# Expert rows packed in blocks of 128 instead of 256, with an expert number for each half of a double tile

## The diff under test

Each expert's rows are rounded up to blocks of 128 rows instead of 256. A tile is still two such blocks, gathered, turned, split and scattered as before, but its two halves may now belong to two experts, so that there is an expert number for each half and TensorE reads two at a tile's start. The bound on the number of tiles falls from 71 to 68. The first layer's matmuls are made for each half with that half's weights, over 128 columns in place of 256, so there are 96 of them in a tile in place of 48. The second layer has as many matmuls as before, with the weights of the half's expert. The routing stage's tables of counts and of expert numbers go by blocks of 128.

```diff
 MT = 256
 SUB = MT // P
-NT = (TOPK * N + E * (MT - 1)) // MT
+NT = ((TOPK * N + E * (P - 1)) // P + SUB - 1) // SUB
 ST = NT * SUB
...
-    etab = sb("etab", [P, NT], I32)
+    etab = sb("etab", [P, ST], I32)
...
-        over = sr("over", [P, E, CAP // MT])
+        over = sr("over", [P, E, CAP // P])
...
-        passed, e_of = sr("passed", [P, NT, E]), sr("e_of", [P, NT])
+        passed, e_of = sr("passed", [P, ST, E]), sr("e_of", [P, ST])
...
-            then(dve.scalar_tensor_tensor(out=slot_f[:, :], in0=tbase[:, :], scalar=float(MT), in1=rank[:, :], op0=ALU.mult, op1=ALU.add))
+            then(dve.scalar_tensor_tensor(out=slot_f[:, :], in0=tbase[:, :], scalar=float(P), in1=rank[:, :], op0=ALU.mult, op1=ALU.add))
...
             for half in range(2):
                 f = 2 * c + half
-                for ci in range(DC):
-                    for w, a in ((0, 0), (0, 1), (1, 0)):
-                        i = pe.matmul(ps_h[:, c % 2, half * MT:(half + 1) * MT], weights(v, w, ci * F + f * P, P), xT[:, b, a, ci],
-                                      start=(ci == 0 and w == 0 and a == 0), stop=(ci == DC - 1 and w == 1))
+                for s in range(SUB):
+                    lo, hi = s * P, (s + 1) * P
+                    for ci in range(DC):
+                        for w, a in ((0, 0), (0, 1), (1, 0)):
+                            i = pe.matmul(ps_h[:, c % 2, half * MT + lo:half * MT + hi], weights(v[s], w, ci * F + f * P, P), xT[:, b, a, ci, lo:hi],
+                                          start=(ci == 0 and w == 0 and a == 0), stop=(ci == DC - 1 and w == 1))
             i.then_inc(h_ps, 1)
...
-                        i = pe.matmul(ps_y[:, b, s, 0:D], h_hl[:, c % HR, a, half * MT + s * P:half * MT + (s + 1) * P], weights(v, w, at, D),
+                        i = pe.matmul(ps_y[:, b, s, 0:D], h_hl[:, c % HR, a, half * MT + s * P:half * MT + (s + 1) * P], weights(v[s], w, at, D),
...
-        def expert_of(t):
-
-            return pe.value_load(etab[0:1, t:t + 1] if isinstance(t, int) else etab[0:1, bass.ds(t, 1)], min_val=0, max_val=E - 1)
+        def experts_of(t):
+
+            return [pe.value_load(etab[0:1, SUB * t + s:SUB * t + s + 1], min_val=0, max_val=E - 1) for s in range(SUB)]
...
         for t in range(NT):
-            before, v = v, expert_of(t)
+            before, v = v, experts_of(t)
             run(t, t % 2, v, before)
```

More of the change, by code:

```diff
@@ L64 @@
 C_CNT = C_PB + ST + SPARE
-C_LT8 = C_CNT + CAP // MT
+C_LT8 = C_CNT + CAP // P
 C_TILE = C_LT8 + E * E
-C_COL = C_TILE + NT
+C_COL = C_TILE + ST
 C_COLR = C_COL + TOPK * B
@@ L1113, in _ @@
             dve.wait_ge(cnt_ps, 1)
-            then(dve.tensor_tensor(over[:, :, :], ps_cnt[:, 0:E].unsqueeze(2).to_broadcast([P, E, CAP // MT]),
-                                   cst[:, C_CNT:C_CNT + CAP // MT].unsqueeze(1).to_broadcast([P, E, CAP // MT]), ALU.is_gt))
+            then(dve.tensor_tensor(over[:, :, :], ps_cnt[:, 0:E].unsqueeze(2).to_broadcast([P, E, CAP // P]),
+                                   cst[:, C_CNT:C_CNT + CAP // P].unsqueeze(1).to_broadcast([P, E, CAP // P]), ALU.is_gt))
             then(dve.tensor_reduce(ntile[:, :], over[:, :, :], AX, ALU.add))
@@ L1163, in _ @@
                     hot(NB * q + j, j)
-            then(dve.tensor_tensor(passed[:, :, :], cst[:, C_TILE:C_TILE + NT].unsqueeze(2).to_broadcast([P, NT, E]),
-                                   last[:, :].unsqueeze(1).to_broadcast([P, NT, E]), ALU.is_ge))
+            then(dve.tensor_tensor(passed[:, :, :], cst[:, C_TILE:C_TILE + ST].unsqueeze(2).to_broadcast([P, ST, E]),
+                                   last[:, :].unsqueeze(1).to_broadcast([P, ST, E]), ALU.is_ge))
             dve.memset(pick[:, ST:ST + SPARE, :], 0.0)
@@ L1461, in pack_constants @@
     c[:, C_PB:C_PB + ST + SPARE] = N + (np.arange(ST + SPARE)[None] % SUB) * P + p[:, None]
-    c[:, C_CNT:C_CNT + CAP // MT] = np.arange(CAP // MT)[None] * MT
+    c[:, C_CNT:C_CNT + CAP // P] = np.arange(CAP // P)[None] * P
     c[:, C_LT8:C_LT8 + E * E] = (np.arange(E)[:, None] > np.arange(E)[None]).reshape(1, E * E)
-    c[:, C_TILE:C_TILE + NT] = np.arange(NT)[None]
+    c[:, C_TILE:C_TILE + ST] = np.arange(ST)[None]
     c[:, C_COL:C_COL + TOPK * B] = np.arange(TOPK * B)[None] - TOPK * B
```

## The computation

```python
x = x + tanh(g_xattn) * xattn(layernorm(x), ctx)        # windowed attention, 16 heads
x = x + tanh(g_ffn)   * ffn(layernorm(x))

def ffn(x):                       # N = 8192 tokens, D = 256, F = 1024, E = 8
    top_logits, top_idx = top_k(x @ w_g.T, 2)
    probs = softmax(top_logits)
    rank  = position of each (token, choice) among the rows of its expert
    valid = rank < 2560
    buf[top_idx, rank] += x * valid
    h   = square(relu(einsum('ecd,edf->ecf', buf, c_fc)))
    out = einsum('ecf,efd->ecd', h, c_proj)
    return sum over the two choices of out[top_idx, rank] * probs * valid
```

## Baseline

| | before |
|---|---|
| median of three runs | 1515.71 us (1513.03 to 1517.64) |
| the profiled execution's own time | 1517.11 us |
| its span in the trace | 1515.3 us |
| mean granted TensorE clock | 0.944 of full speed |
| TensorE products busy | 1373.4 us (91%) |
| TensorE weight loads busy | 1128.0 us (74%), overlapping the products |
| VectorE, ScalarE, GpSimd busy | 1080.1, 921.0, 719.2 us |
| chain that ended last, TensorE's first layer and second layer | 25% and 25% |

### Its profile

One profiled execution on the slowest core, in us unless ns is written; L12 is line 12 of the kernel. 1 busy time (PEld: TensorE's weight loads), 2 busy tenths in 40 slices (PEclk: granted clock), 3 DMA queues, 4 the chain that ended last, 5 costly groups with the idle time before them and its releaser, 6 DMA issues.

```text
span 1515.3 us, 44266 instructions
## 1 busy us (share of the span) xinstructions
PE 1373.4 (91%) x15839; PEld 1128.0 (74%) x15839; DVE 1080.1 (71%) x2320; ACT 921.0 (61%) x1687; POOL 719.2 (47%) x747
## 2 busy tenths in 40 slices
PE   4789889898989898658899999999999999999996
PEld 2567667676767667512798989989898989998995
DVE  5788989898989899799555555565656565656553
ACT  3677676777777775648455555555555555555553
POOL 3455555545555553300445454545555554545454
PEclk9998999999999998955899999999999999999998
DMA  4234444444444433393233333333323233333332
GB/s 163 85 115 133 125 127 120 126 123 124 127 119 127 123 96 99 118 321 130 48 48 53 50 52 52 52 52 52 51 49 54 49 53 48 54 48 53 51 53 43
DMA packets 101282, 135.15 MB, mean 89 GB/s; under 512 B 19200, under 2 KB 79776, under 8 KB 100064
## 3 DMA queue, kind: packets, MB, share of 16 engines
q1 hardware_dynamic: 73632, 93.44, 20.1%
q0 software_dynamic: 27456, 38.96, 16.2%
HBM read 72.84 MB, written 53.23 MB: 83 GB/s over the span
## 4 chain that ended last, share of the span: by engine, by line
PE 51%; issue 0%; DMA 0%; POOL 0%; ACT 0%; DVE 0%; POOLq 0%
PE pe_h L1355 25%; PE pe_y L1369 25%; PE pe_x L1337 2%; DMA rows_in<-xn_rows,idx_st 0%; POOL out_rows L1273 0%; DVE xe_T L1412 0%; ACT xe_T L1295 0%; ACT y_sb L1306 0%; POOL rows_in L1263 0%; DVE idx_st L1402 0%; POOLq L1272 0%
## 5 line engine op out<-in xcount | busy, mean ns | idle before, releaser
L1355 PE MATMUL pe_h<-xe_T,we_sb 128*128 128x256 f16 x3408 | 419.8, 273 | 1.6 <-DVE xe_T L1412 1.6
L1369 PE MATMUL pe_y<-we_sb,h_hl 128*128 x3408 | 418.1, 273 | 0.0
L1418 DVE TENSOR_TENSOR sq_sb<-r_sb 128x512 f32<-128x512 f32 x284 | 196.0, 690 | 309.0 <-ACT r_sb L1316 309.0
L1355 PEld LDWEIGHTS pe_h<-xe_T,we_sb 128*128 x3408 | 334.1, 98 | 41.3 <-issue 2.0
L1369 PEld LDWEIGHTS pe_y<-we_sb,h_hl 128*128 128x128 f16 x3408 | 333.5, 98 | 37.8
L1263 POOL DMA_INDIRECT rows_in<-xn_rows,idx_st x146 | 147.2, 1008 | 413.0 <-DVE idx_st L1402 335.2
L1273 POOL DMA_INDIRECT out_rows<-y_sb,idx_st x142 | 256.4, 1806 | 46.7 <-issue 43.1
L1316 ACT ACTIVATE r_sb<-pe_h 128x512 f32<-128x512 f32 x284 | 167.8, 591 | 147.5 <-PE pe_h L1355 147.5
L1421 DVE TENSOR_TENSOR h_hl<-sq_sb,h_hl 128x512 f16<-128x512 f32 x284 | 196.7, 693 | 11.0
L1320 ACT ACTIVATE h_hl<-r_sb 128x512 f16<-128x512 f32 x284 | 179.1, 631 | 9.1
L1306 ACT ACTIVATE y_sb<-pe_y,p_st 128x256 f32<-128x256 f32 x142 | 67.2, 474 | 186.7 <-PE pe_y L1369 177.6
(11 more groups left out here) (161 smaller groups left out, 2030.4 us busy)
## 6 DMA issues: line engine op xcount, KB each, us to landing
wp_raw<-in_w SPq DMA_DIRECT2D x64, 256.0 KB, 4.3
w_split<-wp_s SPq DMA_DIRECT2D x64, 256.0 KB, 3.4
we_sb<-w_split SPq DMA_DIRECT2D x8, 2048.0 KB, 15.0
xg<-in_x SPq DMA_DIRECT2D x16, 512.0 KB, 4.4
cg<-in_ctxT SPq DMA_DIRECT2D x16, 512.0 KB, 4.7
out_rows<-x SPq DMA_DIRECT2D x64, 128.0 KB, 2.4
xn_rows<-xn SPq DMA_DIRECT2D x64, 128.0 KB, 1.7
vw<-vw SPq DMA_DIRECT2D x32, 192.0 KB, 2.8
```

The lines of the kernel that those rows point to most:

```text
L1355: i = pe.matmul(ps_h[:, c % 2, half * MT:(half + 1) * MT], weights(v, w, ci * F + f * P, P), xT[:, b, a, ci], start=(ci == 0 and w == 0 an ...
L1369: i = pe.matmul(ps_y[:, b, s, 0:D], h_hl[:, c % HR, a, half * MT + s * P:half * MT + (s + 1) * P], weights(v, w, at, D), start=(c == 0 and ...
L1418: dve.tensor_tensor(sq_sb[:, c % 2], r_sb[:, c % 2], r_sb[:, c % 2], ALU.mult).then_inc(sq_done, 1)
```

## Timing with the edit

Slower: a run takes 14.3% more time than it did.

| | before | after |
|---|---|---|
| median | 1516.48 us (1513.03 to 1517.64) | 1733.8 us (1732.19 to 1734.1) |
| ratio, with 95% interval | | 1.1434 (1.1420 to 1.1449) |
| span of the profiled execution | 1515.3 us | 1732.3 us |
| period of a tile in the expert stage | 10.92 us | 14.62 us |

The change made the kernel 14% slower. The stage accounts for all of it: 71 x 10.92 = 775 us before and 68 x 14.62 = 994 us after, 219 us more, against 217 us measured. The period is the mean distance between the first number readings of neighbouring tiles in the trace, without the first and last few tiles.

What follows compares the result with a forecast made beforehand. TensorE was taken as the only limit of the expert stage: 71 tiles of 10.92 us, 775 us, become 68 of 11.04 us, 751 us. The net saving of 25 us gives 1490 us, range 1483 to 1530.

Steps and rivals of the forecast that it cites:

- The price of the narrow products: Expert stage, first layer: a 128-column product with its load hidden takes 53.3 + 2.5 = 55.8 ns, making the tile 11.04 us.
- the rival of a load that runs after each product: Expert stage: weight loads not hidden under products, a pair 53 + 28 = 81 ns, about 1655 us; chance 0.05.
- the 2.5 ns beyond them: First layer: time a pair carries beyond its columns, 2.5 ns over 106.7 ns for 256 columns, kept for 128 columns.
- the sum: Expert stage tile on TensorE: 96 products of 109.2 ns and four transposes of 0.44 us, 10.92 us before; 11.04 after.
- The score products: Evidence that loads hide: 29 pairs, each with a 128-column load, ran at 28 to 35 ns, not needing 98 ns.
- The second number reading: Each tile: reading may cost up to 2 us of TensorE's sequencer; 1 us bare a tile gives 1490 + 68 = 1558 us.
- the saving forecast from 68 tiles in place of 71: Expert stage: three tiles fewer, 3 x 10.92 = 32.8 us saved; net 25 us with tiles of 11.04 us.

## Looking back

### Why the prediction was wrong

The prediction was 1490 us, a gain of 25 us, in a range of 1483 to 1530. The kernel took 1733.8 us.

- **The main cause.** After the change TensorE's sequencer sets the pace of the expert stage, and not the array. A tile has 96 address instructions in place of 48, and after none of them does the sequencer's next record start sooner than 124 ns: 12.63 us. Two readings of expert numbers add 1.33 us and the semaphore waits 0.66 us, which makes the measured period of 14.62 us with hardly any standing still in it, while the products need 11.04 us. With the two halves sharing one expert number, and so 48 address instructions, but all products and both readings kept, the kernel took 1497.35 us, 236 us less. Taking away just 16 address instructions a tile, in the second layer, brought 136 us.

- **The price of the narrow products was right.** The forecast was that a product of 128 columns takes 55.8 ns with its weight load hidden, and a tile 11.04 us. With the weight addresses fixed when the kernel is built, the groups of 24 took 1.34 us, 55.8 ns each, a tile 11.04 us, and the kernel 1492.63 us. So the rival of a load that runs after each product, priced at 81 ns a pair and 1655 us, did not occur. The trace of the changed kernel alone would have fitted it, as its first layer was busy for 528.3 us with 6,528 products, 81 ns each; that it ran at 55.8 ns with the addresses shared or fixed shows that the 81 ns were the sequencer's. The forecast's 106.7 ns for 256 columns at 2.4 GHz, and the 2.5 ns beyond them, fit the spacing from product to product at a granted clock of 1.00. In the trace before it is 109.2 ns at 256 half-precision columns and 215.6 ns at 512 (attention stage, L583), and with fixed weight addresses 55.8 ns at 128. From 128 to 256 columns that is 53.3 ns more, 2.4 columns per ns.

- **The step that failed: the sum had terms for the array alone.** The forecast took the tile as the sum of its products and transposes and charged nothing for the sequencer, since in the trace before the groups followed one another without a gap. That absence showed that the sequencer had slack, not how much, and the change used up more than there was. The slack was to be read from the sequencer's records: 48 address instructions at 124 ns, one reading of 0.65 us and six waits of 0.106 us, 7.2 us of 10.92. The same count for the changed code, 96 x 0.124 + 1.3 + 0.6 = 13.8 us, is above the 11.04 us of the products, and would have given about 1490 + 68 x 2.76 = 1678 us, most of the way to the 1733.8 us measured; the rest is mostly that an address instruction took 130 to 132 ns on average.

- **The count of address instructions was not in the prediction.** The forecast counted products and weight loads, 48 that become 96 in the first layer, and took the second layer as unchanged because its matmuls are. But there the two halves had shared each address, and two expert numbers end that: 16 address instructions a tile become 32.

- **The score products were the wrong evidence for the sequencer.** The forecast leaned on the products of attention scores, which ran at 28 to 35 ns a pair and so did show that a weight load need not take the 98 ns it is shown with. But the trace has no FUSED_REGOPS on their line, L641, so they said nothing of products with address instructions among them.

- **The second number reading, named as the strongest way to be slower, was seen but is a small part.** It was put at up to 2 us of the sequencer a reading, and priced at 1 us left bare in each tile, 68 us in all. A reading took 0.65 us. Gaps of 1 us did appear at tile starts, 64 us in the stage. A third reading, made and not used, cost 48 us, 0.74 us a tile in the period. But with both readings kept and 48 address instructions the gaps were gone: the readings are bare because the address instructions have used up the slack.

- **What the fewer tiles are worth.** With one number for both halves the kernel is faster than before by the ratio 0.9867 (0.9851 to 0.9884), 20 us; with fixed addresses it is 24 us faster. So the saving forecast from 68 tiles in place of 71 exists, and the sequencer takes back about ten times as much: 236 to 241 us.

### What to carry to other kernels

Count what TensorE's sequencer has to do for each tile as well as what its array does. Here each distinct weight address behind a register cost an address instruction, at 124 ns or more, and each number reading 0.65 us. With six semaphore waits at 0.106 us these prices make 13.8 us a tile after, 11.9 us with one number in the second layer and 14.5 us with a third reading, all above the 11.04 us of the products, and the tiles took 14.62, 12.60 and 15.36 us. They make 7.2 us before and 7.9 us with one number for both halves, and those tiles took 10.92 and 11.11 us, the time of their products to within 0.1 us. Splitting the products made the array's sum hardly larger, 5.36 us against 5.24 in the first layer. The second expert number doubled the address instructions, 48 to 96, and 16 of those added are in the second layer, where the number of products stayed the same. A busy engine without gaps, as in the trace before, showed that its sequencer kept up, not with what margin, and the gaps of 0.46 to 1.80 us that were put down to "issue" were a reason to look at the sequencer's own records.

### What the runs showed of the hardware

- An address instruction of 46 ns on TensorE's sequencer was followed by the sequencer's next record 124 ns after its start (median and minimum, in both layers, before and after). That is somewhat longer than a product of 256 columns took (109 ns) and more than twice one of 128 (55.8 ns). One or two products stand between two of them in the program; what fills the 78 ns behind the 46 stays open.
- Reading one number of the table of expert numbers into a register took about 0.65 us of the sequencer, by the medians before and after: 0.36 us from the start of TENSOR_LOAD to the FUSED_REGOPS behind it, 0.21 us from there to SEQ_ASSERT, and 0.08 us from there to the next record.
- Weight loads that are shown with 98 ns each kept up at one per 55.8 ns beside products of all 128 rows and 128 columns, when the weight addresses were fixed or shared by the two halves of a tile: 1.34 us for 24 pairs at a granted clock of 1.00.
